# The token list of the last mixture-of-experts layer: choices innermost in the one-hot rows, scaled on ScalarE

## The diff under test

The one-hot tiles turn their last two dimensions about: 128 numbers, and within each the eight choices. `numbers16` is written out in that shape on POOL (each number eight times). The scaling of `in_block` goes from POOL to ACT and its factor is now token + 1, one value per partition and tile, a column `token1`. PE's operands are picked out with a step of eight elements. The sum is then token + 1, or 0 where no token stands, so the end has two operations on DVE: one that is the partition's number + 1 where the sum is 0, and one that adds it and takes 1 away. The token list holds the same numbers as before.

```diff
-        numbers16, from_slot = sb("numbers16", [P, P], F16), sb("from_slot", [P, TILES, chosen], F16)
+        numbers16, token1 = sb("numbers16", [P, P, chosen], F16), sb("token1", [P, TILES])
+        unused_token = sb("unused_token", [P, P])
-        in_block = sb("in_block", [P, TILES, chosen, P], F16)
-        in_slot = sb("in_slot", [P, TILES, chosen, P], F16)
+        in_block = sb("in_block", [P, TILES, P, chosen], F16)
+        in_slot = sb("in_slot", [P, TILES, P, chosen], F16)
...
-            nc.gpsimd.tensor_copy(numbers16[:, :], numbers)
             nc.gpsimd.memset(ones_bf[:, :], 1.0)
+            nc.gpsimd.tensor_copy(numbers16[:, :, :], numbers.unsqueeze(2).broadcast_to([P, P, chosen]))
+            nc.gpsimd.tensor_scalar(token1[:, :], token, 1.0, None, ALU.add)
...
-        one_hot = lambda digit, i: (digit[:, i, :].unsqueeze(2).broadcast_to([P, chosen, P]),
-                                    numbers16[:, :].unsqueeze(1).broadcast_to([P, chosen, P]))
+        one_hot = lambda digit, i: (digit[:, i, :].unsqueeze(1).broadcast_to([P, P, chosen]), numbers16[:, :, :])
...
-                nc.vector.scalar_tensor_tensor(from_slot[:, :, :], slot16[:, :, :], -1.0,
-                                               token.unsqueeze(2).broadcast_to([P, TILES, chosen]),
-                                               ALU.mult, ALU.add).then_inc(digits_ready, 1)
...
-                nc.vector.tensor_scalar(token_ids[:, :], k.bank(2)[:, :P], token[:, 0:1], None, ALU.add)
+                step(nc.vector.tensor_scalar(unused_token[:, :], k.bank(2)[:, :P], 0.0, token1[:, 0:1],
+                                             ALU.is_equal, ALU.mult))
+                nc.vector.scalar_tensor_tensor(token_ids[:, :], k.bank(2)[:, :P], -1.0, unused_token[:, :],
+                                               ALU.add, ALU.add)
...
-            @block_.gpsimd
-            def _(pool):
-                pool.wait_ge(digits_ready, 2)
                 for i in range(TILES):
-                    pool.wait_ge(by_block, i + 1)
-                    nc.gpsimd.tensor_tensor(in_block[:, i, :, :], in_block[:, i, :, :],
-                                            from_slot[:, i, :].unsqueeze(2).broadcast_to([P, chosen, P]),
-                                            ALU.mult).then_inc(scaled_ready, 1)
+                    act.wait_ge(by_block, i + 1)
+                    nc.scalar.activation(in_block[:, i, :, :], in_block[:, i, :, :], ACT.Copy,
+                                         scale=token1[:, i:i + 1]).then_inc(scaled_ready, 1)
...
-                        last = nc.tensor.matmul(k.bank(2)[:, :P], in_slot[:, i, n, :], in_block[:, i, n, :],
+                        last = nc.tensor.matmul(k.bank(2)[:, :P], in_slot[:, i, :, n], in_block[:, i, :, n],
```

## The program it belongs to

```python
def _moe_forward(hidden_states, gate_weight, w_gate, w_up, w_down):
    x = hidden_states.reshape(-1, h)                        # 1024 tokens x 256
    logits = x @ gate_weight.T                              # 64 experts
    scores = softmax(logits)
    topk_w, topk_idx = top_k(scores, 8)
    topk_w = topk_w / sum(topk_w)
    expanded = repeat(x, 8)
    order = argsort(topk_idx.reshape(-1))                   # copies sorted by expert
    group_sizes = zeros(64).at[flat_ids].add(1)
    g = ragged_dot(expanded[order], w_gate, group_sizes)
    u = ragged_dot(expanded[order], w_up, group_sizes)
    out = ragged_dot(silu(g) * u, w_down, group_sizes)
    return sum(out[inverse_order].reshape(-1, 8, h) * topk_w, axis=1)
x = _layernorm(x + _L3_ffn_ref(x, ...))
```

## Baseline

| | |
|---|---|
| median of 3 runs | 1993.46 us (1992.19 to 1999.12) |
| profiled execution, its own time | 2002.99 us |
| its span | 2001.2 us |
| mean granted TensorE clock | 0.831 |
| busy in the span | PE 76%, PEld 46%, DVE 60%, ACT 41%, POOL 29% |
| routing block's last instructions | line 2455 starts at 1666.48 us |

### One profiled run, no edit

How to read it: one execution, slowest core, us unless ns; L and a number is a source line. 1 busy time by engine, 2 the same in 40 slices (tenths; PEclk the granted TensorE clock), 3 DMA queues, 4 the chain that set the end, 5 groups by cost and what they waited for, 6 DMA issues and landing times. The chain is left out here.

```text
span 2001.2 us, 26001 instructions
## 1 busy us (share of the span) xinstructions
PE 1519.1 (76%) x8419; PEld 924.1 (46%) x8419; DVE 1192.4 (60%) x2274; ACT 829.3 (41%) x1630; POOL 575.2 (29%) x585
## 2 busy tenths in 40 slices
PE   6899779985267477777899987998997945999900
PEld 4656435554143122245344444335564634888800
DVE  3537642246745799987999984543365464444343
ACT  3237421213624665634999972210463101333300
POOL 0100200212020699944000001112102426555375
PEclk9999889997689699998555558998798956999955
DMA  2100000011000000001343330000000005999932
GB/s 83 58 10 2 2 21 1 24 55 48 1 29 0 0 1 0 0 1 76 59 74 73 72 64 32 0 0 1 1 2 15 1 21 172 336 342 342 313 102 87
DMA packets 117813, 126.19 MB, mean 63 GB/s; under 512 B 75088, under 2 KB 93648, under 8 KB 116272
## 3 DMA queue, kind: packets, MB, share of 16 engines
q1 hardware_dynamic: 108512, 99.48, 16.3%
q0 software_dynamic: 9168, 25.05, 3.9%
HBM read 88.97 MB, written 18.74 MB: 54 GB/s over the span
## 5 line engine op out<-in xcount | busy, mean ns | idle before, releaser
L1639 POOL TENSOR_TENSOR l_drive<-l_area,l_xpad 128x512 f32<-128x512 f32 x128 | 158.4, 1270 | 88.6 <-ACT l_xpad L1657 88.6
L436 POOL TENSOR_TENSOR rstd<-var,minus_half 128x1 f32<-128x1 f32 x96 | 61.1, 637 | 368.2 <-DVE var L407 368.2
L1613 PE MATMUL psum<-l_drive,consts 128*128 128x512 f32 x256 | 136.2, 635 | 37.7 <-DVE l_drive L1704 37.7
L2032 ACT ACTIVATE l2x_rings<-psum,l2x_mx,l2x_q_s 128x1024 f32<-128x1024 f32 x128 | 154.3, 1205 | 8.6 <-DVE l2x_mx L2003 6.5
L1989 DVE TENSOR_REDUCE l2x_mx<-psum 128x1 f32<-128x1024 f32 x128 | 155.6, 1217 | 0.9 <-PE psum L1955 0.9
L1698 DVE TENSOR_TENSOR_SCAN l_state<-psum,l_drive 128x512 f32<-128x512 f32 x128 | 152.5, 1212 | 5.1 <-ACT psum L1670 4.5
L2510 POOL DMA_INDIRECT l3f_rows<-moe_rows,l3f_token_ids x127 | 120.6, 949 | 97.8 <-PE psum L2537 90.2
L1955 PE MATMUL psum<-l2x_kT,l2x_qT 48*128 48x512 bf16 x256 | 130.0, 612 | 14.1 <-ACT l2x_rings L2032 5.8
L355 ACT ACTIVATE XT<-psum 128x256 f32<-128x256 f32 x88 | 33.9, 385 | 242.5 <-PE psum L376 242.5
L2548 PE MATMUL psum<-l3f_xT,l3f_of_expert 128*96 128x128 f32 x1016 | 134.0, 276 | 0.0
L2595 DVE COPY l3f_xT<-psum 128x256 f32<-128x256 f32 x127 | 53.9, 424 | 133.0 <-PE psum L2537 123.4
(11 more groups left out here) (477 smaller groups left out, 3340.2 us busy)
## 6 DMA issues: line engine op xcount, KB each, us to landing
l3f_of_expert<-in_experts SPq DMA_DIRECT2D x127, 320.0 KB
moe_out<-l3f_y_out SPq DMA_DIRECT2D x127, 128.0 KB
arena<-in_pack SPq DMA_DIRECT2D x1, 3660.0 KB, 12.1
arena<-in_pack SPq DMA_DIRECT2D x1, 3277.0 KB, 10.7
arena<-in_pack SPq DMA_DIRECT2D x1, 2688.0 KB, 9.8
arena<-in_pack SPq DMA_DIRECT2D x1, 2303.0 KB, 8.7
l3f_rows<-moe_rows,l3f_token_ids POOLq DMA_INDIRECT x127
arena<-in_pack SPq DMA_DIRECT2D x1, 1538.0 KB, 6.7
```

The lines of the kernel that those rows point to most:

```text
L1613: nc.tensor.matmul(sum_bank(c), k.identity[:, :], drive[:, (4 * i + c) % 8, :], start=n == 0, stop=n == states - 1, skip_group_check=True) ...
L1639: nc.gpsimd.tensor_tensor(drive[:, (4 * i + c) % 8, :], dx[:, c, half * HALF:(half + 1) * HALF], b_copy[:, i % 2, :], ALU.mult).then_inc(d ...
L2032: nc.scalar.activation(e[:, i % 3, :], score_banks(i).rearrange("p b t -> p (b t)"), ACT.Exp, bias=mx[:, i % 4, 1:2], scale=q_s[:, i:i + 1 ...
```

## Forecast, written ahead of the run

The token-list loop, with DVE and POOL holding each other up, was taken as the bound. Rebuilt at 1.22 us per tile on DVE, it ends at 1645.9 instead of 1666.83: 20.9 less than 1993.46, 1973 us, range 1969 to 1986.

## On the chip

New time over old: 0.9917, so faster.

| | before | after |
|---|---|---|
| median | 1994.53 us (1992.19 to 1999.12, 4 runs) | 1979.54 us (1976.42 to 2013.23, 4 runs) |
| profiled execution, its own time | 2002.99 us | 1979.10 us |
| its span | 2001.2 us | 1977.3 us |

The ratio after to before is 0.9917, 95% interval 0.9891 to 0.9942: the change is 16.6 us faster (11.6 to 21.7), where 20.9 were forecast. The interval holds that forecast too, so it is the profile and not the time that tells the cases apart. (Single runs over 1.5% slower than the fastest of the same kernel, such as the one of 2013.23 us, are left out of all ratios.)

What follows compares the result with a forecast made beforehand.

Steps and rivals of the forecast that it cites:

- The likeliest case: Whole kernel as built, with PE's matmul at 0.10 us: 1973 us, own range 1970 to 1976, chance 0.52.
- the first rival: PE pays for operand gaps and becomes the bound: at 0.25 us per matmul 15 us less, 1978.5; chance 0.20.
- What bounds the kernel: Token-list loop of the routing block: DVE and POOL hold each other up, 3.97 us per tile; its loss passes one for one.
- POOL's multiply costs its own time and slows DVE: Token-list loop: POOL's multiply takes 2.81 us, and DVE's in_block 2.91 beside it against 1.22 without.
- The comparisons at 0.69, 0.61 from start to start: DVE's sixteen one-hot comparisons: 0.69 us each instead of 1.22, as adjacent two-byte elements go by twos; 1.22 per tile.
- The second rival: DVE's comparisons stay at the single rate, 1.13 us from start to start: 13.1 us less, 1980.4; chance 0.13.
- ACT: Eight scalings of in_block on ACT: 1.14 us each, 1.04 from start to start, following DVE; only the last counts.
- The end: End of the token list: one operation on the 128x128 counts becomes two chained, 0.35 each, 0.39 us more.
- The cast on POOL: Logits block: POOL's 128x128 cast becomes 128x1024 plus one small operation, some 1.2 us, hidden and priced nothing.
- I take 0.10: PE's 64 list matmuls, operands stepping 16 bytes: 0.10 us each as before, bound only from 0.15.
- so DVE doesn't wait: Early in the list, PE's turn of the expert row is over at 1635.5, so DVE loses no time to it.
- The third rival: PE's gaps make 64 matmuls outlast the old loop: 0.44 us each gives 1990.5, 0.88 gives 2018.6; slower's chance 0.07.

Runs made afterwards that it cites:

- the last series: Kernel before, the change and a version with both PE operands at 2-element steps, timed on one chip: medians 2003.9, 1990.9 and 1983.4 us.
- The step of 2: Against the change, both PE operands step over 2 elements (4 bytes) instead of 8: list 13.33 us, ratio to before 0.9879 (0.9826 to 0.9933).

## Afterwards

### Why the prediction was right, and where it was not

The time, 1979.5 us, lies in the range (1969 to 1986), and the sign and what bounds the kernel were right. The likeliest case, 1973, was not what happened: the time lies in the range because the range was drawn wide enough for the first rival. Some of it is luck in the level as well. In the last series the same kernel took 1990.9 us, with before at 2003.9; the difference to before is what a forecast can get right. By its steps:

- **What bounds the kernel** held. The block is paid one for one: the stretches ahead and behind are the same to 0.4 us in two profiles with the same clock in the sublayer ahead.
- **POOL's multiply costs its own time and slows DVE** held in its effect, and was the larger part: 13.0 us alone. The 2.81 us were not all its own, though: 1.05 of them it waited behind in_slot (1647.66 - 1646.61), and 1.76 were the multiply.
- **The comparisons at 0.69, 0.61 from start to start** held (0.67 to 0.69 long, and 1627.99 to 1628.59, 0.60, is typical of the starts). The second rival, 1.22, did not come.
- **ACT** held: 1.15 us each, six in 7.18, which follows DVE's 1.21.
- **The end** held: 0.35 and 0.29 against 0.39 more. **The cast on POOL** was hidden, and shorter than the 1.2 us that I had estimated:

```profile
1601.17 1.04 POOL L2387 CAST l3f_numbers<-arena 128x1024 f16<-128x1024 f32 x1
```

- **"I take 0.10" for PE's matmul is the step that failed.** It was 0.234, above the 0.15 from which PE becomes the bound. The first rival came true, near the 0.25 at which it was worked out: 15 us were priced, 15.7 measured. It had 0.20 of the chance and the forecast 0.52. The same step spoils "so DVE doesn't wait" for the expert row: PE's first eight matmuls took 2.03 us, and DVE waited 0.94 us at line 2450.
- **The rest of the sum** held. The step of 2 is the forecast with PE at its 0.10: the forecast adds up to 1645.9 - 1632.37 = 13.5 us for the list, and that kernel has 13.33.

The reason why I took the dense value was wrong as well. I had argued that at half clock PE asks for its columns at half pace, which would give the operand's reads time. But the read has a fixed time of 1.8 ns per element, longer than a column takes even at 1.2 GHz (0.10 us / 128 = 0.8 ns), so the low clock could not hide it. What the Trainium skill says in Advanced Engine Details and Errata, section "SBUF Cachelines", of a different line at each access was a better guide than the row that was nearest in shape, type and clock, since that row differs in the very thing that the change changes.

The third rival, loads and streams one after the other at up to 0.88 us, did not come either: the loads stayed at 145 ns beside the matmuls.

### What to carry to other kernels

A layout chosen for one engine is read by another: before elements are put innermost for DVE, look at the step with which PE's moving operand then reads, and split the inner dimension (here 8 into 2 groups of 4 or 4 of 2) so that both are served. That split was measured at 1.2 GHz only. When an instruction of DVE takes its own time plus that of a POOL instruction beside it, moving POOL's work to ACT gives POOL's time back, and DVE's own remains. And compare spans stretch by stretch: here 10 us of a profile's gain lay in code that no one had touched.

### What the runs showed of the hardware that I had not expected

- PE's moving operand with a step of 16 bytes (two-byte elements) takes 0.225 us for 128 columns at 1.2 GHz, and 0.235 with the same step in the stationary operand, at 2.4 and at 1.2 GHz alike. With 8 bytes in both it is 0.115, with 4 bytes and dense 0.100 (all three at 1.2 GHz). The stationary operand's step of 16 bytes costs 20 ns of a weight load, hidden.
- A two-input comparison on DVE and a multiply of two tensors on POOL hardly run side by side. A comparison that starts later ends 0.55 us (of 0.67 alone) or 1.08 us (of 1.21) behind POOL. One that starts 0.16 us earlier keeps its own time, and POOL ends 1.75 us behind it. So POOL's 2.81 us with the one layout and 2.27 with the other hold the same 1.75 us of multiply.
- ACT's scaling of the same data beside DVE's comparisons costs them nothing: 0.69 us for the first in_block, with ACT idle, and 0.67 to 0.69 for those with ACT busy beside them.
- TensorE's granted clock fell from 1.00 to 0.50 while it ran 64 matmuls of step 16 bytes without a pause.
